# Channel mix of an adaLN block: shift columns and gate rows in two buffers by sequence parity

**Profiler page.** How to read it: one execution, slowest core, us unless ns; L and a number is a source line. 1 busy time by engine, 2 the same in 40 slices (tenths; PEclk the granted TensorE clock), 3 DMA queues, 4 the chain that set the end, 5 groups by cost and what they waited for, 6 DMA issues and landing times. The chain is left out here.

```text
span 5132.6 us, 100302 instructions
## 1 busy us (share of the span) xinstructions
PE 4194.3 (82%) x38840; PEld 3728.5 (73%) x38840; DVE 3420.6 (67%) x5239; ACT 2870.1 (56%) x4832; POOL 2110.5 (41%) x1668
## 2 busy tenths in 40 slices
PE   2788888888888888883888888888888888488789
PEld 0677777777777777773888878877788787376667
DVE  2677777777777777764777777777677776355454
ACT  1555555555555555544666665666666665455554
POOL 0344444444444444430333333333333343545454
PEclk6899999999999999986999999999999999799899
DMA  3000101010100101002000000000010000312220
GB/s 128 28 30 34 38 33 38 31 38 34 38 33 26 38 35 36 34 20 80 26 27 26 27 26 28 27 26 26 26 36 26 26 26 18 126 60 81 74 82 35
DMA packets 100740, 208.48 MB, mean 41 GB/s; under 512 B 10872, under 2 KB 11384, under 8 KB 99704
## 3 DMA queue, kind: packets, MB, share of 16 engines
q1 hardware_dynamic: 100224, 201.59, 11.3%
HBM read 134.31 MB, written 67.24 MB: 39 GB/s over the span
## 5 line engine op out<-in xcount | busy, mean ns | idle before, releaser
L384 PE MATMUL l_ring<-l_u_hi,l_wi_lo 128*128 128x256 f32 x4608 | 1320.1, 286 | 93.5 <-ACT l_raw L622 72.9
L384 PE MATMUL l_ring<-l_u_lo,l_wi_hi 128*128 128x256 f32 x4608 | 1302.6, 283 | 0.0
L384 PE MATMUL l_ring<-l_u_hi,l_wi_hi 128*128 128x256 f32 x4608 | 1300.5, 282 | 0.0
L861 DVE SCALAR_TENSOR_TENSOR l_xc<-l_raw,l_prm,l_xc 128x256 f32<-128x256 f32 x1536 | 966.6, 670 | 235.9 <-ACT l_xc L631 217.7
L384 PEld LDWEIGHTS l_ring<-l_u_hi,l_wi_lo 128*128 128x128 f32 x4608 | 883.3, 192 | 118.5 <-ACT l_raw L622 86.4
L384 PEld LDWEIGHTS l_ring<-l_u_lo,l_wi_hi 128*128 128x128 f32 x4608 | 881.8, 191 | 8.4
L384 PEld LDWEIGHTS l_ring<-l_u_hi,l_wi_hi 128*128 128x128 f32 x4608 | 879.7, 191 | 0.0
L1022 POOL TENSOR_TENSOR l_rhs<-l_cum,l_small 32x1024 fp32r<-32x1024 f32 x256 | 490.4, 1916 | 543.6 <-PE l_wide L446 503.2
L1051 POOL TENSOR_TENSOR l_g<-l_g 128x512 f32<-128x512 f32 (+2 forms) x384 | 352.4, 918 | 861.0 <-ACT l_g L692 840.9
L460 PE MATMUL l_wide<-l_xs,l_e 128*64 128x64 f32 x8192 | 320.7, 236 | 297.2 <-DVE l_e L893 297.1
L893 DVE TENSOR_TENSOR l_e<-l_e,l_ps_m 128x1024 f32<-128x1024 f32 x256 | 312.6, 1221 | 372.0 <-ACT l_e L680 368.0
(11 more groups left out here) (146 smaller groups left out, 8497.1 us busy)
## 6 DMA issues: line engine op xcount, KB each, us to landing
l_res<-h_scratch SPq DMA_DIRECT2D x128, 256.0 KB, 3.8
h_scratch<-l_res SPq DMA_DIRECT2D x128, 256.0 KB, 2.1
l_hn<-in_x SPq DMA_DIRECT2D x32, 512.0 KB, 4.1
h_scratch<-l_hn SPq DMA_DIRECT2D x32, 512.0 KB, 2.8
l_hn<-h_scratch SPq DMA_DIRECT2D x32, 512.0 KB, 3.8
f_x<-in_x SPq DMA_DIRECT2D x16, 1024.0 KB, 7.3
f_h<-h_scratch SPq DMA_DIRECT2D x16, 1024.0 KB, 9.3
out<-f_x SPq DMA_DIRECT2D x64, 256.0 KB, 2.0
```

What stands on the lines that cost most here:

```text
L384: last = nc.tensor.matmul(out, a, c, start=(k == 0), stop=(k == n - 1))
L861: ins = nc.vector.scalar_tensor_tensor(out=acc, in0=raw[:, k, tap:tap + TB], scalar=prm_sb[:, w:w + 1], in1=acc, op0=ALU.mult, op1=ALU.add)
```

**Starting point.**

| | us |
|---|---|
| median of 3 runs | 5140.51 |
| lowest, highest run | 5129.84, 5142.9 |
| the profiled execution, its own time | 5134.48 |
| its span in the profile | 5132.6 |
| TensorE busy | 4194.3 (82%) |
| VectorE busy | 3420.6 (67%) |
| ScalarE busy | 2870.1 (56%) |
| GpSimd busy | 2110.5 (41%) |

**Computes.**

```python
x = x + ga * attn(h)                       # ga: one row of 512 gates for each sequence
h = _layernorm(x) * (1 + cb) + sb          # cb, sb: one row each for each sequence
x_prev = concatenate([zeros((B, 1, C)), h[:, :-1, :]], axis=1)
xr = mu_r * h + (1 - mu_r) * x_prev
xk = mu_k * h + (1 - mu_k) * x_prev
r = sigmoid(xr @ W_r)
k_act = square(relu(xk @ W_k))
x = x + gb * (r * (k_act @ W_v))           # gb: one row for each sequence
```

**Patch.**

`shift` and `gates` get a second buffer. Sequence b uses buffer b mod 2 (which is u div 2, since a group holds two sequences), with one semaphore for each buffer. At the start the rows and columns of sequences 0 and 1 are all loaded. After that an odd body, behind its four stores, loads ga, gb and shift of sequence b+2 into the buffer that sequence b leaves, and then x and h of tile i+4. The load of the shift at the start of the odd body is gone.

```diff
-        gates = sb("gates", [P, 2, DM])
+        gates = sb("gates", [P, 2, 2, DM])
-        shift = sb("shift", [P, 2, KD])
+        shift = sb("shift", [P, 2, 2, KD])
...
-            load_ga(0)
+            load_ga(0, 0)
             load(0, 0)
...
-            load_shift(0)
-            load_gb(0)
+            load_shift(0, 0)
             for k, n in enumerate(order):
                 sp.dma_start(stage[k], w3[n].rearrange("p k n -> p (k n)")).then_inc(s_stage[k], 16)
             load(0, 1)
+            load_ga(1, 1)
+            load_shift(1, 1)
+            load_gb(0, 0)
+            load_gb(1, 1)
             for u in (2, 3):
                 sp.wait_ge(s_wlo, u)
-                if u == 2:
-                    sp.wait_ge(s_ga, halves * NT)
-                    load_ga(1)
                 load(0, u)
 
             def body(g, u, left):
                 i, b = tile(g, u), seq(g, u)
-                if u % 2 and left:
-                    sp.wait_ge(s_ht, halves * KD * (b + 1))
-                    load_shift(b + 1)
                 for t in range(NT):
                     sp.wait_ge(s_y, NT * i + t + 1)
                     sp.dma_start(out[bass.ds(i * T + t * P, P), :], x[:, u, t, :]).then_inc(s_store[u], 16)
-                if u % 2:
-                    if left > halves:
-                        sp.wait_ge(s_ga, halves * NT * (b + 2))
-                        load_ga(b + 2)
-                    if left:
-                        sp.wait_ge(s_gb, halves * NT * (b + 1))
-                        load_gb(b + 1)
+                if u % 2 and left == slots:
+                    sp.wait_ge(s_ga, halves * NT * (b + 1))
+                    load_ga(b + halves, u // 2)
+                    sp.wait_ge(s_gb, halves * NT * (b + 1))
+                    load_gb(b + halves, u // 2)
+                    sp.wait_ge(s_ht, halves * KD * (b + 1))
+                    load_shift(b + halves, u // 2)
...
             def edge(g, u):
                 i = tile(g, u)
-                act.wait_ge(s_shift, 16 * (seq(g, u) + 1))
+                act.wait_ge(s_shift[u // 2], 16 * (g + 1))
...
             def residual(g, u):
                 i = tile(g, u)
-                pool.wait_ge(s_gal, 16 * (seq(g, u) + 1))
+                pool.wait_ge(s_gal[u // 2], 16 * (g + 1))
...
-                pool.wait_ge(s_gbl, 16 * (seq(g, u) + 1))
+                pool.wait_ge(s_gbl[u // 2], 16 * (g + 1))
```

More of the change, by code:

```diff
@@ L1138, in channel_mix @@
         s_store = [sem(f"store{u}") for u in range(slots)]
-        s_gal, s_gbl, s_shift = sem("ga_loaded"), sem("gb_loaded"), sem("shift")
+        s_gal, s_gbl = [sem("ga_loaded0"), sem("ga_loaded1")], [sem("gb_loaded0"), sem("gb_loaded1")]
+        s_shift = [sem("shift0"), sem("shift1")]
         s_ga, s_x2 = sem("ga"), sem("x2")
@@ L1188, in load, with load_ga, load_shift, load_gb @@
                 sp.dma_start(h2[:, u % 2], h_in[rows, :].rearrange("(t p) d -> p t d", p=P)).then_inc(s_load[u], 16)
[L1190 to L1200, removed]
-            load_ga(0)
+            def load_ga(b, k):
+                sp.dma_start(gates[:, k, 0, :], mod_dram[bass.ds(b, 1), 2 * DM:3 * DM].broadcast_to([P, DM])
+                             ).then_inc(s_gal[k], 16)
+            def load_shift(b, k):
+                sp.dma_start(shift[:, k], mod_cols[bass.ds(b, 1)].rearrange("o p (s k) -> (o p) s k", s=2)
+                             ).then_inc(s_shift[k], 16)
+            def load_gb(b, k):
+                sp.dma_start(gates[:, k, 1, :], mod_dram[bass.ds(b, 1), 5 * DM:6 * DM].broadcast_to([P, DM])
+                             ).then_inc(s_gbl[k], 16)
+            load_ga(0, 0)
             load(0, 0)
@@ L1316, in affine @@
                 nc.scalar.activation(ht[:, d, 1:], ps_t[:, d % 2, :], ACT.Identity,
-                                     bias=shift[:, 0, d:d + 1], scale=shift[:, 1, d:d + 1]).then_inc(s_ht, 1)
+                                     bias=shift[:, u // 2, 0, d:d + 1], scale=shift[:, u // 2, 1, d:d + 1]).then_inc(s_ht, 1)
             def previous(g, u, d):
@@ L1512, in residual @@
                 i = tile(g, u)
-                pool.wait_ge(s_gal, 16 * (seq(g, u) + 1))
+                pool.wait_ge(s_gal[u // 2], 16 * (g + 1))
                 pool.wait_ge(s_load[u], 32 * (g + 1))
                 for t in range(NT):
-                    nc.gpsimd.tensor_tensor(h2[:, u % 2, t, :], h2[:, u % 2, t, :], gates[:, 0, :], ALU.mult
+                    nc.gpsimd.tensor_tensor(h2[:, u % 2, t, :], h2[:, u % 2, t, :], gates[:, u // 2, 0, :], ALU.mult
                                             ).then_inc(s_ga, 1)
@@ L1547, in body @@
                     inv_std(*after(g, u, 2))
-                pool.wait_ge(s_gbl, 16 * (seq(g, u) + 1))
+                pool.wait_ge(s_gbl[u // 2], 16 * (g + 1))
                 for t in range(NT):
                     pool.wait_ge(s_o, NT * i + t + 1)
-                    nc.gpsimd.tensor_tensor(rs[:, t, :], rs[:, t, :], gates[:, 1, :], ALU.mult
+                    nc.gpsimd.tensor_tensor(rs[:, t, :], rs[:, t, :], gates[:, u // 2, 1, :], ALU.mult
                                             ).then_inc(s_gb, 1)
```

**After the run.** Run time went down by 1.4%.

The changed kernel takes 5062.8 us (median of 4 runs, 5057.9 to 5067.2) against 5137.5 us (median of 4 runs, 5129.8 to 5142.9). The ratio is 0.9855, 95% interval 0.9837 to 0.9874: 74.7 us less. The forecast was 68.1 us less and 5072, range 5048 to 5099. The profiled execution took 5067.2 us, its span 5065.3.

What follows compares the result with a forecast made beforehand. The prediction took the late 4 KB shift load, queued on SyncE behind stores and x/h loads, to stall odd bodies; 71.7 us gained less 3.6 back gives 68.1, so 5140.5 - 68.1 = 5072.4 us, range 5048 to 5099.

Steps and rivals of the forecast that it cites:

- Part 1: Odd bodies: shift load issued two bodies ahead, cover over 70 us, so ScalarE's 7 waits go; at most 88.5 us gained.
- Part 2: Odd bodies: residual meets VectorE, new TensorE waits of 1.5 us (W_r) and 0.9 (W_v); body 37.7 us, gain 71.7.
- The bare body: Body 14, without GpSimd's residual or TensorE waits: 35.3 us, taken as the lower bound for odd bodies.
- Part 3: Gates: ga is still asked for behind the odd body's stores, so GpSimd's 26.5 us of waits and long even bodies stay.
- The 3.6 us expected back in even bodies: Loss in even bodies: last additions, last store and ga come later, taken as 0.6 us in each of 6.
- Part 4: Start of the kernel: two loads added and several reordered on SyncE; taken as 0, with 2 us to either side.
- The sum: Whole kernel: 71.7 - 3.6 = 68.1 us gained, from a median of 5140.5 to 5072.4 us; chance 0.60.
- A: Rival: no new wait in the odd body, which falls to 35.3 us; gain 88.5, time 5052 us; chance 0.14.
- B: Rival: odd body as long as the even one, 41.7 us; gain 43.7, time 5097 us; chance 0.17.
- C: Rival: GpSimd's wait for ga goes as well, even bodies fall to 37.7 us; time 5044 us; chance 0.05.
- D: Rival: ScalarE's `edge` still waits, now for something else; time near 5140 us; chance 0.02.
- E: Rival: slower, TensorE granted a lower clock once stalls go; at 0.8 costs 132 us, time 5205 us; chance 0.02.

Runs made afterwards that it cites:

- one half of the change alone: Only the shift columns in two buffers, loaded behind the odd body's stores, gates as in the kernel before; ratio 0.9862 to the kernel before.
- The small residual: Changed kernel with each of GpSimd's eight residual operations cut from 512 to 8 columns, waits and DMAs kept; 5005.0 us, ratio 0.9745 to the kernel before.
- the kernel with ga early: Changed kernel with the load of ga for sequence b+2 moved ahead of the odd body's four stores; 5051.2 us, ratio 0.9823 to the kernel before.
- The gate half alone: Only the gates in two buffers, one buffer of shift columns loaded as in the kernel before; ratio 1.0004 to the kernel before.
- the swap of the sigmoid: On the kernel with ga early, ScalarE's second sigmoid moved ahead of the third quarter's `previous`; 5039.0 us, ratio 0.9816 to the kernel before.

**Why the prediction was right, point by point.**

- *Part 1, the shift is early.* Right. Both waits left the list, and one half of the change alone gives the whole ratio. The cover is 32 us and not "over 70": the stores ahead of the issue end in the next body. Against a landing of at most 7.2 us it is enough. The term was 5 x 11.2 + 12.0 + 3.7 = 71.7 us by the forecast. The odd bodies of the two traces give 59.2 us for five, 11.5 and 3.9 for bodies 1 and 13: 74.7. (The lengths of 49.7 and 41.4 before were read across two views that stand 0.16 us apart; within one they are 49.5 and 41.2.)
- *Part 2, what is late next.* Right in kind and place: the last result of W_r waits for the sigmoid, the third of W_v for `gate_v`. Each was sized a little too long. In the seven odd bodies the first took 0.4 to 1.9 us, 1.1 in the mean (forecast 1.5), the second 0.6 (forecast 0.9). The profile counts such a wait from the modelled end of a matmul, 0.39 - 0.23 = 0.16 us behind the usual start of the next, so each costs 0.16 more than it shows: 1.3 and 0.8. In body 5 the residual started 4.4 us in (taken: 5.5), so the second pair of mixings took 2.44 and not 3.51 us, and `previous` came at +19.9 and not +20.8; `gate_v` followed 10.3 us behind it, as taken. The small residual shows the cause: without it both waits go. The clock did not fall behind these waits, as taken, but that was partly luck: in the kernel with ga early it fell behind waits of 1.8 us in three bodies, and in the changed kernel body 1 had one of 1.9.
- *The bare body.* Taken as 35.3 us from body 14 before, which took 34.9 after. Neither is the bare odd body: without their waits the seven odd bodies after are 35.1 to 35.2 us each, and bodies 2 to 13 with the small residual take just that. Of the 3.0 us that the odd bodies brought beyond the forecast, this is some 0.9; the waits, 0.3 us shorter in each of seven, are the larger part.
- *Part 3, the gates.* Right. The gate half alone has the ratio 1.0004. Moving the issue shows what was left in it. The 3.6 us expected back in even bodies were 1.5, within the bounds given (0 and 5.4).
- *Part 4, the start.* Right, 60.2 us in both traces.
- *The sum.* 68.1 us forecast, 73.6 in the traces of bodies 1 to 14 (the 74.7 of the odd bodies and 0.4 of body 14, less the 1.5), 74.7 by the medians; that the two 74.7 agree is chance. Of the 9.6 us between the forecast 5072.4 and the measured 5062.8, 5.5 are these sizes and 3.0 the median of before, which four runs put at 5137.5 and three at 5140.5. The 1.1 left are within the spread of the runs.
- *The rivals.* A (bare odd bodies) and B (odd as long as even) failed by the bodies' length; C by the waits for ga, which stayed; D by the missing wait; E by the clock: mean granted 0.93 from 4380 us on after, 0.89 before.

**What to carry to other kernels.**

A small transfer that holds up an engine is first a question of where it stands in the issuing queue's list: look at what is ahead of it, and when its buffer is really free; moving one issue did here what two buffers did. When a stall of one engine goes, ask which work of others ran beside it for free: GpSimd's residual did, and took some 2 us in each odd body as soon as VectorE worked at the same time. An engine slowed by a neighbour need not be freed from it; it is enough to order the lists so that the bottleneck's next release doesn't stand behind the slowed part. And look at the longest single wait as well as at the sum: the swap of the sigmoid made the sum smaller and one wait longer, and the low clock took back most of it.

**What the runs showed of the hardware.**

Two VectorE mixings with two operands in SBUF take 1.4 us alone and 3.4 to 3.6 beside GpSimd's 512-column operations, which themselves go from 1.3 to 1.6 to 1.8 us. Beside operations of 8 columns they keep 1.4, and GpSimd alone pays: its short ones go from 0.20 to as much as 0.75 us. VectorE and then GpSimd in body 6 of the kernel with the small residual:
```profile
4656.77 1.42 DVE L1446 SCALAR_TENSOR_TENSOR f_mixed<-f_ht,f_prm,f_mixed 128x512 f32<-128x512 f32 x2 [1.26 <-ACT f_mixed L1323]
```
```profile
4657.55 0.70 POOL L1514 TENSOR_TENSOR f_h<-f_h,f_gates 128x8 f32<-128x8 f32 x1
```

A longer wait of TensorE can cost more than its own length, since the granted clock can fall behind it (1.00 is 2.4 GHz, 0.50 is 1.2 GHz). In bodies 1 to 14 of the twelve traces it fell behind every wait of 2.3 us and more, behind none of up to 1.7 us, and behind some of 1.8 to 2.0 us: in the kernel with ga early it stayed at 1.00 around the wait of 1.87 us in body 6 and fell behind that of 1.84 us in body 7. So the length of the wait does not decide it alone. Columns: length, PE busy, granted clock, DMA share, GB/s. First the changed kernel around a wait of 4.9 us, then bodies 6 and 7 with ga early:
```profile
4697.00:4702.00 5.00, 0.07 (x2) 0.80 0.00 0
4702.00:4708.00 6.00, 6.00 (x17) 0.60 0.01 4
4708.00:4718.00 10.00, 10.00 (x45) 1.00 0.07 26
```
```profile
4692.00:4708.00 16.00, 13.66 (x58) 1.00 0.01 5
4732.00:4735.00 3.00, 3.00 (x11) 0.70 0.00 0
```
The even bodies 2 to 12 of the changed kernel are the bare 35.2 us, their wait of 3.8 to 4.9, and 1.2 to 2.5 us more; this last part is my estimate of what the low clock takes.
